# Layer 2: probabilities times v for the first key block as three f32r passes on high and low parts

### What is the reference?

```python
x = x + layernorm(attention_1(layernorm(x)))     # q, k: rms norm with scales; softmax over all keys
x = x + layernorm(ffn_layer(layernorm(x)))
# ffn_layer(h):
h = h + attention_2(layernorm(h))                # biases, rope, causal mask
h = h + moe(layernorm(h))                        # 4 experts, top 2
# attention_2, the part that changes:
probs = softmax(where(causal, q @ k.T / sqrt(128), min))
out = probs @ v
return out @ wo + bo
```

### What was edited?

In layer 2, v's first key block and the transposed probabilities against it are kept as a high part in f32r (ScalarE's copy out of PSUM, into the bytes that the fp32 values had) and a low part (VectorE subtracts the high part from what stands in PSUM). probs_v multiplies high by high, high by low and low by high for that block, and the second block as before. The semaphores that told of ScalarE's copies now go up with VectorE's subtraction for the probabilities, and first-block v has one of its own, v0_low_done. The calls of the layer-2 units, and of the last unit of layer 1, stand in other orders on ScalarE, VectorE and TensorE; the steady unit is shown.

```diff
+        probsT_at = nc.sbuf_base
         probsT = sb("probsT", [2, NT, T])
+        v0_low = sb("v0_low", [GW], F32R)
+        probsT0_low = sb("probsT0_low", [2, T], F32R)
+        v0_part = [nc.alloc_sbuf_tensor_at("v0_high", [P, GW], F32R, offset=v_at)[:], v0_low[:]]
+        probsT_high = nc.alloc_sbuf_tensor_at("probsT_high", [P, 2, NT, T], F32R, offset=probsT_at)
+        probsT0_part = [probsT_high[:, :, 0], probsT0_low]
...
             def copy_probsT(U, h, layer):
...
                 if layer == 0:
-                    last = act.activation(dst, ps_tr[h % 2][:], ACT.Copy)
+                    act.activation(dst, ps_tr[h % 2][:], ACT.Copy).then_inc(probsT_copied, 1)
                 else:
-                    act.activation(dst[:, 0:T], ps_tr[h % 2][:, 0:T], ACT.Copy)
-                    last = act.activation(dst[:, T + P:2 * T], ps_tr[h % 2][:, T + P:2 * T], ACT.Copy)
-                last.then_inc(probsT_copied, 1)
+                    act.activation(probsT0_part[0][:, h % 2], ps_tr[h % 2][:, 0:T], ACT.Copy)
+                    act.activation(dst[:, T + P:2 * T], ps_tr[h % 2][:, T + P:2 * T], ACT.Copy).then_inc(probsT_high_done, 1)
...
+            def copy_v_2(U, t, V):
+                act.wait_ge(proj_done, 6 * V + 5 + t)
+                if t == 0:
+                    act.wait_ge(pv_done, 4 * U + 4)
+                    act.activation(v0_part[0], ps_proj[0][:], ACT.Copy).then_inc(v_high_done, 1)
+                else:
+                    act.activation(v[:, 1], ps_proj[1][:], ACT.Copy).then_inc(v_copied, 2)
...
@@ ScalarE @@
             def unit_2(U):
                 V = U + 1
                 heads, heads_v = first_head(act, U), first_head(act, V)
+                add_bias(V, 0, heads_v)
                 exp_head(U, 0, 1)
                 exp_head(U, 1, 1)
-                add_bias(V, 0, heads_v)
                 add_bias(V, 1, heads_v)
+                exp_head(U, 2, 1)
                 copy_probsT(U, 0, 1)
-                exp_head(U, 2, 1)
                 copy_probsT(U, 1, 1)
                 exp_head(U, 3, 1)
                 add_bias(V, 2, heads_v)
                 o_high(U, 0, 1, heads)
-                add_bias(V, 3, heads_v)
                 copy_probsT(U, 2, 1)
                 copy_probsT(U, 3, 1)
+                add_bias(V, 3, heads_v)
                 o_high(U, 1, 1, heads)
-                copy_v(U, 0, V)
-                copy_v(U, 1, V)
+                copy_v_2(U, 0, V)
+                copy_v_2(U, 1, V)
...
@@ VectorE @@
+            def low_probsT0(U, h):
+                dve.wait_ge(probsT_high_done, 4 * (U - UL) + h + 1)
+                dve.tensor_tensor(probsT0_part[1][:, h % 2], ps_tr[h % 2][:, 0:T], probsT0_part[0][:, h % 2].bitcast(F32),
+                                  ALU.subtract).then_inc(probsT_copied, 1)
+
+            def low_v0(V):
+                dve.wait_ge(v_high_done, V - UL + 1)
+                dve.tensor_tensor(v0_part[1][:], ps_proj[0][:], v0_part[0].bitcast(F32), ALU.subtract).then_inc(v0_low_done, 1)
...
             def unit_2(U):
                 V = U + 1
                 heads = first_head(dve, U)
                 row_max(U, 0, 1)
                 row_max(U, 1, 1)
+                rotate_a(V, 0)
                 normalise(U, 0, 1)
+                row_max(U, 2, 1)
                 normalise(U, 1, 1)
-                row_max(U, 2, 1)
                 row_max(U, 3, 1)
-                rotate_a(V, 0)
                 normalise(U, 2, 1)
+                low_probsT0(U, 0)
+                low_probsT0(U, 1)
+                normalise(U, 3, 1)
                 rotate_b(V, 0)
-                normalise(U, 3, 1)
+                rotate_a(V, 1)
+                o_low(U, 0, 1, heads)
+                low_probsT0(U, 2)
+                low_probsT0(U, 3)
                 rotate_b(V, 1)
                 rotate_sum(V, 0)
-                o_low(U, 0, 1, heads)
-                rotate_a(V, 1)
+                rotate_b(V, 2)
+                rotate_a(V, 2)
+                o_low(U, 1, 1, heads)
                 rotate_sum(V, 1)
-                rotate_a(V, 2)
+                rotate_b(V, 3)
+                low_v0(V)
                 rotate_a(V, 3)
-                rotate_b(V, 2)
-                o_low(U, 1, 1, heads)
                 rotate_sum(V, 2)
-                rotate_b(V, 3)
                 rotate_sum(V, 3)
                 add_y(U)
...
@@ TensorE @@
+                    if i == 0 and layer == 1 and not (isinstance(V, int) and V == UL):
+                        pe.wait_ge(v0_low_done, V - UL)
+                    elif i < 2:
...
+                if layer == 1 and h == 0:
+                    pe.wait_ge(v0_low_done, U - UL + 1)
                 base = (h % 2) * T
-                pe.matmul(ps_o[:, base:base + T], v[:, 0, h * D:(h + 1) * D], probsT[:, h % 2, 0], start=True, stop=(layer == 1))
+                if layer == 0:
+                    pe.matmul(ps_o[:, base:base + T], v[:, 0, h * D:(h + 1) * D], probsT[:, h % 2, 0], start=True, stop=False)
+                else:
+                    for n, (a, w) in enumerate(PASSES):
+                        pe.matmul(ps_o[:, base:base + T], v0_part[a][:, h * D:(h + 1) * D], probsT0_part[w][:, h % 2],
+                                  start=(n == 0), stop=(n == 2), skip_group_check=True)
                 q0 = 0 if layer == 0 else P
                 pe.matmul(ps_o[:, base + q0:base + T], v[:, 1, h * D:(h + 1) * D], probsT[:, h % 2, 1, q0:T],
                           start=False, stop=True, skip_group_check=(layer == 1)).then_inc(pv_done, 1)
...
             def unit_2(U, xT_count, w_u, w_v):
                 V = U + 1
                 nl = 1
                 scores(U, 0, 1, (xT_copied, xT_count))
+                project(V, 0, nl, w_v)
                 scores(U, 1, 1)
-                project(V, 0, nl, w_v)
                 project(V, 1, nl, w_v)
                 scores(U, 2, 1)
+                scores(U, 3, 1)
+                project(V, 2, nl, w_v)
                 transpose_probs(U, 0, 1)
-                scores(U, 3, 1)
                 transpose_probs(U, 1, 1)
-                project(V, 2, nl, w_v)
+                project(V, 3, nl, w_v)
                 probs_v(U, 0, 1)
                 probs_v(U, 1, 1)
-                project(V, 3, nl, w_v)
                 transpose_probs(U, 2, 1)
                 transpose_probs(U, 3, 1)
                 project(V, 4, nl, w_v)
+                out_project(U, 0, w_u)
                 probs_v(U, 2, 1)
                 probs_v(U, 3, 1)
                 project(V, 5, nl, w_v)
-                out_project(U, 0, w_u)
                 out_project(U, 1, w_u)
                 out_project(U, 2, w_u)
                 out_project(U, 3, w_u)
```

More of the change, by code:

```diff
@@ L85, in build @@
         qkT_part = [sb("qkT_high", [2, GH, T], F32R), sb("qkT_low", [2, GH, T], F32R)]
+        v_at = nc.sbuf_base
         v = sb("v", [NT, GW])
@@ L173, in build @@
         qk_ready = sem("qk_ready")
+        v_high_done = sem("v_high_done")
+        v0_low_done = sem("v0_low_done")
         v_copied = sem("v_copied")
@@ L182, in build @@
         probs_done = sem("probs_done")
+        probsT_high_done = sem("probsT_high_done")
         probsT_copied = sem("probsT_copied")
@@ L737, in unit_1_last @@
                 exp_head(U, 0, 0)
+                add_bias(V, 1, 0)
                 exp_head(U, 1, 0)
+                copy_probsT(U, 0, 0)
                 exp_head(U, 2, 0)
-                copy_probsT(U, 0, 0)
-                add_bias(V, 1, 0)
+                add_bias(V, 2, 0)
                 copy_probsT(U, 1, 0)
-                add_bias(V, 2, 0)
+                add_bias(V, 3, 0)
                 exp_head(U, 3, 0)
+                copy_probsT(U, 2, 0)
                 o_high(U, 0, 0)
-                add_bias(V, 3, 0)
-                copy_probsT(U, 2, 0)
                 copy_probsT(U, 3, 0)
+                copy_v_2(U, 0, V)
                 o_high(U, 1, 0)
-                copy_v(U, 0, V)
-                copy_v(U, 1, V)
+                copy_v_2(U, 1, V)
                 xT_out(n, b, 0)
@@ L760, in unit_2_first @@
                 add_bias(V, 0, heads_v)
+                copy_probsT(U, 0, 1)
                 exp_head(U, 2, 1)
                 add_bias(V, 1, heads_v)
-                copy_probsT(U, 0, 1)
                 exp_head(U, 3, 1)
                 copy_probsT(U, 1, 1)
-                copy_probsT(U, 2, 1)
-                o_high(U, 0, 1, heads)
                 add_bias(V, 2, heads_v)
                 add_bias(V, 3, heads_v)
+                o_high(U, 0, 1, heads)
+                copy_probsT(U, 2, 1)
                 copy_probsT(U, 3, 1)
+                copy_v_2(U, 0, V)
                 o_high(U, 1, 1, heads)
-                copy_v(U, 0, V)
                 xT_out(n, b, 0)
-                copy_v(U, 1, V)
+                copy_v_2(U, 1, V)
             def unit_2(U):
@@ L801, in unit_2_epilogue @@
                 heads_v = first_head(act, V)
-                add_bias(V, 0, heads_v)
```

(160 more changed lines are left out.)

1 line of the change is left out of this document (removed).

### What does the profiler show before the change?

How to read it: one execution, slowest core, us unless ns; L and a number is a source line. 1 busy time by engine, 2 the same in 40 slices (tenths; PEclk the granted TensorE clock), 3 DMA queues, 4 the chain that set the end, 5 groups by cost and what they waited for, 6 DMA issues and landing times.

```text
span 1433.0 us, 32308 instructions
## 1 busy us (share of the span) xinstructions
PE 1381.2 (96%) x9061; PEld 1240.3 (87%) x9061; DVE 1152.9 (80%) x3135; ACT 895.4 (62%) x2460; POOL 407.5 (28%) x506
## 2 busy tenths in 40 slices
PE   5999999999999999999999999999999999999896
PEld 4888888888888888888889999999999998998785
DVE  6877766766766776988899888888888888887888
ACT  4656656655665665656666666666666666667864
POOL 3434333332322323555531111111111111221454
PEclk9999999999999999999999999999999999999998
DMA  4121212112112112121244444444444444441012
GB/s 147 62 70 61 72 59 70 54 59 73 51 59 73 51 59 81 59 95 70 84 133 136 132 132 133 132 132 132 133 132 132 132 132 109 121 124 52 2 37 66
DMA packets 77539, 130.52 MB, mean 91 GB/s; under 512 B 10912, under 2 KB 17344, under 8 KB 77504
## 3 DMA queue, kind: packets, MB, share of 16 engines
q1 hardware_dynamic: 77360, 130.00, 29.8%
q10 hardware_dynamic: 144, 0.07, 0.0%
HBM read 26.22 MB, written 4.19 MB: 21 GB/s over the span
## 4 chain that ended last, share of the span: by engine, by line
PE 86%; ACT 5%; issue 3%; DVE 3%; POOL 2%; DMA 1%; ACTq 0%; SPq 0%; DVEq 0%; POOLq 0%
PE ps_proj L1638 22%; PE ps_proj L1605 12%; PE ps_y L1727 12%; PE ps_o L1714 8%; PE ps_s L1687 7%; PE ps_tr L1701 7%; PE ps_s L1683 6%; PE ps_o L1716 6%; PE ps_tr L1655 4%; ACT rot_b L896 1%; DMA y<-in_weights 1%; ACT scratch L882 1%; PE ps_proj L1765 1%; PE ps_s L1741 1%; ACT rot_a L896 1%
## 5 line engine op out<-in xcount | busy, mean ns | idle before, releaser
L1035 DVE TENSOR_SCALAR probs<-probs,inv_sum 128x256 f32<-128x256 f32 (+1 forms) x512 | 169.9, 374 | 9.1
L613 ACT ACTIVATE probs<-probs,neg_max 128x128 f32<-128x128 f32 (+1 forms) x256 | 114.0, 452 | 92.9 <-DVE neg_max L1024 92.8
L1727 PE MATMUL ps_y<-w_high,oT_high 128*128 128x256 f32 (+1 forms) x512 | 155.9, 305 | 2.7 <-DVE oT_low L1047 2.0
L1714 PE MATMUL ps_o<-probsT,v 128*128 128x256 f32 x512 | 153.7, 382 | 4.3 <-ACT probsT L593 2.6
L1605 PE MATMUL ps_proj<-xq_high,w_high 128*128 128x256 f32 x512 | 157.0, 307 | 0.0
L379 POOL CAST w_high<-w_stage (+1 forms) x64 | 39.2, 612 | 403.8 <-DMA w_stage<-in_weights 403.7
L1605 PE MATMUL ps_proj<-xq_low,w_high 128*128 128x256 f32 x512 | 144.9, 283 | 0.0
L1605 PE MATMUL ps_proj<-xq_high,w_low 128*128 128x256 f32 x512 | 144.6, 282 | 0.0
L1727 PE MATMUL ps_y<-w_low,oT_high 128*128 128x256 f32 (+1 forms) x512 | 143.8, 281 | 0.0
L1727 PE MATMUL ps_y<-w_high,oT_low 128*128 128x256 f32 (+1 forms) x512 | 143.6, 281 | 0.0
L409 POOL TENSOR_TENSOR meansq<-sumsq,eps_sum 128x4 f32<-128x4 f32 x128 | 28.0, 219 | 389.2 <-DVE sumsq L977 389.2
(11 more groups left out here) (209 smaller groups left out, 4297.0 us busy)
## 6 DMA issues: line engine op xcount, KB each, us to landing
w_stage<-in_weights SPq DMA_DIRECT2D x64, 256.0 KB, 2.6
scratch<-rot_a SPq DMA_DIRECT2D x128, 128.0 KB, 2.3
base_sum<-rot_b SPq DMA_DIRECT2D x128, 128.0 KB, 2.3
xq_high<-xT_high SPq DMA_DIRECT2D x63, 256.0 KB, 2.3
xq_low<-xT_low SPq DMA_DIRECT2D x63, 256.0 KB, 2.4
xv_high<-xT_high SPq DMA_DIRECT2D x63, 256.0 KB, 2.3
xv_low<-xT_low SPq DMA_DIRECT2D x63, 256.0 KB, 2.4
res<-in_x SPq DMA_DIRECT2D x14, 256.0 KB, 2.8
```

What stands on the lines that cost most here:

```text
L613: last = act.activation(probs[:, h, t, 0:n], src, ACT.Exp, scale=1.0 if layer == 0 else -1.0, bias=neg_max[:, h, t:t + 1], accum_out=row_s ...
L1035: last = dve.tensor_scalar(probs[:, h, t, 0:n], probs[:, h, t, 0:n], inv_sum[:, h, t:t + 1], None, ALU.mult)
L1714: pe.matmul(ps_o[:, base:base + T], v[:, 0, h * D:(h + 1) * D], probsT[:, h % 2, 0], start=True, stop=(layer == 1))
L1727: last = pe.matmul(ps_y[:, t * E:(t + 1) * E], oT_part[a][:, h, t * P:(t + 1) * P], w_cols(base, 6 + h // 2, (h % 2) * E, E, w), start=(h ...
```

### How long did it take before?

| | |
|---|---|
| time, median of 3 | 1436.14 us (1435.85 to 1436.14) |
| profiled execution, its own time | 1434.96 us |
| its span in the profile | 1433.0 us |
| TensorE matmul busy | 1381.2 us, 96% of the span |
| TensorE weight load busy | 1240.3 us, 87% |
| VectorE busy | 1152.9 us, 80% |
| ScalarE busy | 895.4 us, 62% |
| GpSimd busy | 407.5 us, 28% |
| mean granted TensorE clock | 0.995 |

### Did it help?

Change in run time: +1.0%.

The changed kernel took 1450.72 us (median of 4, 1447.80 to 1452.58) against 1435.99 us: ratio 1.0101, 95% interval 1.0089 to 1.0114. It is slower by 14.7 us, where 5 us less was forecast.

A forecast was written before the change was run, and what follows sets the result against it. TensorE was taken to bound layer 2, busy for all 17.90 us of a steady unit. Its 0.28 us saving, limited by VectorE at 17.9 us, was to give about 17.75 us, 5 us less over 32 units: 1431 us, range 1423 to 1446.

The forecast's parts named there:

- Saving on TensorE: Layer 2, first key block: three f32r products (0.36 us) replace one fp32 product (0.43 us), saving 0.28 us per unit, 9 us.
- VectorE's added work: Layer 2 unit: five subtractions out of PSUM add 2.2 us, taking VectorE from 15.71 to 17.9 us, with room for less.
- Following the new order of a unit: Layer 2 unit: subtractions come before TensorE reaches the products, rotations fill most of VectorE's idle time; about 17.75 us.
- way to the other side: Layer 2: VectorE tighter, 0.4 us of waits on ScalarE atop 17.9 us; unit 18.3 us, kernel near 1449 us; slower: 0.32.

### Why was the prediction wrong?

The main cause of the 14.7 us is the new orders of the calls, not the arithmetic of the split: they put TensorE's output projection too close behind the products that it depends on, and that costs more than the three passes save. With the new orders and the old fp32 product, without any added work on VectorE, the kernel took 1457.11 us, 21.8 us more than before (1435.28 us beside it). Putting the three passes in, still without the subtractions, took 10.2 us off (1446.91 us); the subtractions brought 3.8 us back (1450.72 us). Sum: 21.8 - 10.2 + 3.8 = 15.4 us, against 14.7 us measured with another set of runs. In one profiled execution each, layer 2's 32 units alone took 584.5 us before, then 603.3, 594.4 and 598.0 us: 18.8 - 9.0 + 3.7 = 13.5 us. Of these 13.5 us, 4.1 lie in the two units at the entry, 7.2 in the 23 steady units behind them and 2.2 in the last seven.

A unit's length is here the step from the addition into y of the unit before it to its own, and the 32 units run from layer 1's last addition to layer 2's last; the steady unit went from 17.90 to 18.20 us.

- Saving on TensorE, forecast 0.28 us a unit and 9 us in all: right. Three passes took 0.35 to 0.36 us instead of 0.43 us, and the steady unit fell from 18.53 to 18.21 us when only the product changed. The 32 units fell by 9.0 us, the kernel's median by 10.2 us.
- VectorE's added work, forecast up to 2.2 us a unit, with room for it: right for the steady unit. The subtractions of 256 columns followed each other at 0.33 us and the one of 512 took 0.60 us, 1.9 us in all. VectorE's busy time rose from 15.71 to 17.16 us in the unit, less than that, and leaving all five out moved the steady unit from 18.20 to 18.21 us, that is not at all. At the entry of layer 2, where layer 1's last epilogue work sits in VectorE's list too, they cost 3.6 us, part of it a fall of TensorE's clock (told at the end), which the forecast did not price.
- "Following the new order of a unit": this is the step that failed. The forecast checked the new lists for one hand-over, from the subtractions to the products that read them, and concluded 17.75 us a unit. It did not check the next one, from the products over ScalarE's high part and VectorE's low part to the next work of TensorE that needs them, and so put that wait at nothing. One projection (1.43 us) had been moved from behind the first pair's products to ahead of them. That left 2.05 us of other work behind them where 3.48 us had been, against 2.26 us from the last product to the output projection. The output products of one head (0.71 us) had been moved ahead of the second pair, which left 2.10 us behind that pair where 2.8 us had been; there VectorE's low part ended at 880.89 us, and the output product that would have started at 880.82 without a wait started at 880.94. Both waits with the slow restart behind them cost about 0.66 us a unit: more than twice the 0.28 us saved. With ScalarE's part of that hand-over shortened by half its columns, and nothing else, the steady unit fell from 18.20 to 17.77 us, and the kernel took 1439.78 us in its one run.
- Late units, those with an epilogue: forecast like the others. They went from 19.66 to 20.32 us, and to 20.31 us without the subtractions, so the orders did this as well. In them TensorE waits about 1.05 us for VectorE's copy of the gate's logits, a wait that shows neither in the kernel before nor with the split in the old orders. In sum it is little: the first of these six units became 1.6 us shorter, and the six together 1.4 us longer. The waits of TensorE, in all, times and longest, from 1200 to 1316 us of the kernel without subtractions:

```profile
PE ps_s L1730 <- DVE logits L1140: 6.3, 6, 1.1
```

- The forecast's way to the other side named a unit of 18.3 us and 1449 us. The sizes fit by chance, the mechanism does not: it had VectorE's work and its waits make the unit long, and without that work the unit is as long (18.21 us).

That rival, VectorE as the tighter engine, had a true core, though, in another kernel. The split in the old orders took 1450.48 us, no better than the change (25.64 + 19.00 us of it at the entry, where 20.72 + 18.07 us stood before): there the subtractions stood ahead of the low part of the attention output in VectorE's list. One rotation of 0.6 us moved behind that call took the steady unit from 18.14 to 17.87 us, and the kernel took 1446.34 us. So neither set of orders that ran serves both hand-overs, the one that the split adds and the one that was there. The price of the orders and that of the split do not add up either: 21.8 us alone and 15.2 us alone, 14.7 us together.

The Trainium skill, "Perfetto Trace Analysis", section "Identifying Performance Opportunities", advises against matmul busy time as a measure of TensorE's headroom and, in its part on strategy, says to look for the gaps on the engine that should be saturated and for the semaphore that ends them. This case agrees: busy was 96% in both profiles, and the 0.23 us gap ended by the low part led to the cause.

### What carries over to other kernels?

Where work moves along a list of calls, go through every hand-over that passes the moved call, and set the time of the hand-over (here 2.26 us over two engines) against the work left between its ends, before counting what the change saves. A saving of 0.28 us a unit on the bounding engine is smaller than one hand-over that is short of cover by two tenths, since the restart adds another two. Splitting such a change into orders alone and arithmetic alone, on the same chip, tells within two runs whether either half pays; here neither did, and the waits in their traces, not the two times, told why.

### What did the runs show of the hardware?

After the same wait the clock fell in one kernel and not in another. In the changed kernel TensorE stood idle for 2.18 us in the first unit of layer 2, waiting for VectorE's normalised rows, and soon after the restart its granted clock fell to 0.50, that is 1.2 of 2.4 GHz, for about three microseconds. One-microsecond stretches of TensorE's work there (start and end us, length, then the busy time of TensorE, its weight loads, VectorE, ScalarE and GpSimd, the granted clock, DMA share and GB/s):

```profile
749.00:750.00 1.00, 0.00 (x0) 0.00 (x0) 0.55 (x2) 0.75 (x3) 0.23 (x1) 1.00 0.00 0
...
752.00:753.00 1.00, 1.00 (x5) 1.00 (x6) 1.00 (x3) 0.97 (x3) 0.04 (x1) 0.50 0.00 0
...
757.00:758.00 1.00, 1.00 (x9) 0.95 (x9) 0.59 (x6) 0.50 (x2) 0.00 (x0) 1.00 0.76 240
```

Twelve output products took 2.93 us there, where they take 1.41 us at full clock (12 of the 24 that took 2.83 us before). With ScalarE's high part shortened, TensorE stood idle at the same place for 2.18 us as well, the clock stayed at 1.00, the same twelve products took 1.68 us, and the unit took 21.40 instead of 22.62 us. Without the subtractions the wait was 0.9 us and the stretch from 733 to 755 us ran at 1.00 instead of 0.93. So of the 3.6 us that the subtractions cost at the entry, about 1.2 us is the clock; this is an estimate, since the kernel that gives it had less work on ScalarE too.

Without the subtractions the clock fell to 0.50 in another place, after one of the six waits of 1.05 us for the gate's logits; that unit took 21.88 us where its like took 20.31 us. The length of a wait thus did not tell by itself whether the clock would fall, and what decides it was not tested. The Trainium skill, "TensorE: Matmul & The Clock Gate", section "What's actually happening", says that the clock depends on how busy the engine has just been, and its table lists two states, 1.2 and 2.4 GHz. The trace agrees on the levels, with 0.50 and 1.00 in stretches that hold no change of level.
